# One layer of a graph network: gathering ahead by the whole ring, and joining strips of sums on VectorE

### What does this kernel compute?

```python
xn = layernorm(x)
summed = segment_sum(xn[src], dst, num_segments=12500)
counts = segment_sum(ones, dst, num_segments=12500)
agg = summed / maximum(counts, 1.0)[:, None]
gnn = relu(agg @ W_l.T + b_l + xn @ W_r.T) + xn
q, k = elu(xn @ wq + bq) + 1, elu(xn @ wk + bk) + 1     # 8 heads of 32
v = xn @ wv + bv
mix = per_head(q @ (k.T @ v) / (q @ k.sum(0) + 1e-6)) @ wo + bo
x1 = x + gnn + mix
out = x1 + layernorm(y + mixture(y))     # y = layernorm(x1), two of eight experts
```

### What was edited?

The gather may lead by all 8 batches, and the indices have two halves, one for each parity of the block. Batches are cut so that no strip ends inside one, and a strip is taken when its batch has been used. One-hot columns go by destination modulo 128, so that the overlapping halves of neighbouring strips lie on the same partitions: VectorE adds them and divides by the counts, and TensorE turns two sums of 128 nodes. Counts are one column: the one-hot is the stationary operand and a column of ones moves. The dense work hangs on the tiles in smaller pieces, and in another order.

```diff
 
-    BATCH = [(0, 4), (4, 8), (8, 12), (12, 17), (17, 21), (21, 25), (25, 29), (29, 34)]
+    BATCH = [(0, 4), (4, 8), (8, 13), (13, 17), (17, 21), (21, 25), (25, 30), (30, 34)]
     NBT = len(BATCH)
     SLOTS = TB // 2
-    AHEAD = 3
+    AHEAD = NBT
 
 
...
-                            in_offset=bass.IndirectOffsetOnAxis(ap=idxb[:, k:k + 1], axis=0))\
+                            in_offset=bass.IndirectOffsetOnAxis(ap=idxb[:, u * TB + k:u * TB + k + 1], axis=0))\
...
-            def indices(b, q):
+            def indices(b, q, u):
 
                 ks = batch_tiles(b, q)
                 if not ks:
                     return
-                if not is_int(b, 0):
-                    act.wait_ge(s[f"gathered{q}"], batch_gathers(b - 1, q))
-                nc.scalar.activation(idxb[:, ks[0]:ks[-1] + 1], idx[:, bass.ds(b * TB + ks[0], len(ks))], ACT.Copy)\
+                if not (isinstance(b, int) and b < 2):
+                    act.wait_ge(s[f"gathered{q}"], batch_gathers(b - 2, q))
+                nc.scalar.activation(idxb[:, u * TB + ks[0]:u * TB + ks[-1] + 1], idx[:, bass.ds(b * TB + ks[0], len(ks))], ACT.Copy)\
                     .then_inc(s["idx_ready"], 1)
...
-            def queries(d):
+            def queries(d, o):
                 pe.wait_ge(s["xt2_ready"], d + 1)
                 wait(pe, s["yt_ready"], d - 1)
-                for o in range(C):
-                    for c in range(C):
-                        ins = mm(pd[:, 1, o * BN:(o + 1) * BN], wq_s[:, c, o * P:(o + 1) * P],
-                                 xT2[:, c * BN:(c + 1) * BN], start=c == 0, stop=c == C - 1)
-                ins.then_inc(s["q_made"], 1)
-
-            def normalizers(d):
+                for c in range(C):
+                    ins = mm(pd[:, 1, o * BN:(o + 1) * BN], wq_s[:, c, o * P:(o + 1) * P],
+                             xT2[:, c * BN:(c + 1) * BN], start=c == 0, stop=c == C - 1)
+                if o == C - 1:
+                    ins.then_inc(s["q_made"], 1)
+
+            def normalizers(d, c):
                 pe.wait_ge(s["phq_made"], d + 1)
+                ins = mm(pd[:, 0, c * BN:(c + 1) * BN], KS_s[:, c, :], pq[:, c * BN:(c + 1) * BN],
+                         start=True, stop=True)
+                if c == C - 1:
+                    ins.then_inc(s["nrm_made"], 1)
+
+            def product(a, w, at, d, h):
                 for c in range(C):
-                    ins = mm(pd[:, 0, c * BN:(c + 1) * BN], KS_s[:, c, :], pq[:, c * BN:(c + 1) * BN],
-                             start=True, stop=True)
-                ins.then_inc(s["nrm_made"], 1)
-
-            def spread_counts(d, v):
-                pe.wait_ge(s["cnt_row"], d + 1)
-                mm(pc[:, v, BN:2 * BN], ones[0:1, :], rc[0:1, :], start=True, stop=True).then_inc(s["cnt_spread"], 1)
-
-            def products(d):
-
+                    ins = mm(pd[:, 2 + h, at:at + D], a[:, c * BN + h * P:c * BN + (h + 1) * P], w[:, c, :],
+                             start=a is xT2 and c == 0, stop=a is not xT2 and c == C - 1, skip_group_check=True)
+                return ins
+
+            def root_product(d, h):
                 wait(pe, s["x1_made"], d)
-                for a, w, at in ((xT2, wrT, 0), (pq, M_s, D), (aggS, wlT, 0)):
-                    if a is pq:
-                        pe.wait_ge(s["qhat_made"], d + 1)
-                    if a is aggS:
-                        pe.wait_ge(s["agg_taken"], d + 1)
-                    for h in range(2):
-                        for c in range(C):
-                            ins = mm(pd[:, 2 + h, at:at + D], a[:, c * BN + h * P:c * BN + (h + 1) * P], w[:, c, :],
-                                     start=a is xT2 and c == 0, stop=a is not xT2 and c == C - 1,
-                                     skip_group_check=True)
-                ins.then_inc(s["o_made"], 1)
+                product(xT2, wrT, 0, d, h)
+
+            def mixed_product(d, h):
+                pe.wait_ge(s["qhat_made"], d + 1)
+                product(pq, M_s, D, d, h)
+
+            def neighbour_product(d, h):
+                pe.wait_ge(s["agg_taken"], d + 1)
+                ins = product(aggS, wlT, 0, d, h)
+                if h == 1:
+                    ins.then_inc(s["o_made"], 1)
 
...
-            def strip_sums(b):
-                return [t for t in range(-1, NS) if not (is_int(b, NB - 1) and LO.index(STRIP * t) >= LAST)]
-
-            def join_strips(d, u):
-                sums = strip_sums(d)
-                pe.wait_ge(s["strip_taken"], NS * d + len(sums))
+            def turn_sums(d, u):
+
+                pe.wait_ge(s["strips_scaled"], d + 1)
                 wait(pe, s["nrm_eps"], d + 1)
-                for t in sums:
-                    c0, c1 = max(STRIP * t, 0), min(STRIP * t + P, BN)
+                for g in range(2):
                     for c in range(C):
-                        ins = mm(pd[:, 0, c * BN + c0:c * BN + c1], strips[:, (NS * u + t + 1) % KEPT, c * P:(c + 1) * P],
-                                 ident[:, c0 - STRIP * t:c1 - STRIP * t], start=t == -1 and c == 0, stop=t == sums[-1],
-                                 skip_group_check=True)
+                        ins = nc.tensor.transpose(pd[:, 0, c * BN + g * P:c * BN + (g + 1) * P],
+                                                  strips[:, NS * u + 2 * g + 1, c * P:(c + 1) * P], ident[:, :])
                 ins.then_inc(s["agg_made"], 1)
 
-            JOIN = 6
-            HOOKS = ((11, products, 1), (11, turn_xn, 0), (13, queries, 0), (22, normalizers, 0), (26, turn_y, 1))
+            DENSE = {1: (root_product, 0, 1), 2: (root_product, 1, 1), 3: (mixed_product, 0, 1),
+                     4: (mixed_product, 1, 1), 12: (neighbour_product, 0, 1), 13: (neighbour_product, 1, 1),
+                     16: (queries, 0, 0), 17: (queries, 1, 0), 24: (normalizers, 0, 0), 25: (normalizers, 1, 0)}
+            TURN_SUMS, TURN_X, TURN_Y = 9, 14, 27
+
+            def dense(b, k, u):
+                late = not is_int(b, 0)
+                if k == TURN_SUMS and late:
+                    turn_sums(b - 1, 1 - u)
+                if k == TURN_X:
+                    turn_xn(b)
+                if k == TURN_Y and late:
+                    turn_y(b - 1)
+                if k in DENSE:
+                    work, part, back = DENSE[k]
+                    if late or not back:
+                        work(b - back, part)
 
             def stage3(b, u):
                 if is_int(b, NB):
-                    spread_counts(b - 1, 1 - u)
-                    join_strips(b - 1, 1 - u)
-                    products(b - 1)
+                    for part in (root_product, mixed_product):
+                        for h in range(2):
+                            part(b - 1, h)
+                    turn_sums(b - 1, 1 - u)
+                    for h in range(2):
+                        neighbour_product(b - 1, h)
                     turn_y(b - 1)
                     return
                 last_block = is_int(b, NB - 1)
                 for q in range(NBT):
                     ks = batch_tiles(b, q)
                     for k in ks:
-                        if k == JOIN and not is_int(b, 0):
-                            spread_counts(b - 1, 1 - u)
-                            join_strips(b - 1, 1 - u)
-                        for at_tile, work, back in HOOKS:
-                            if k == at_tile and not (back and is_int(b, 0)):
-                                work(b - back)
+                        dense(b, k, u)
                         if k == ks[0]:
                             pe.wait_ge(s["oh_ready"], NBT * b + q + 1)
...
-                        ins = mm(pa[:, t % 2, :], oh[:, slot, :], msgs[:, k, :, :].rearrange("p s d -> p (s d)"),
-                                 start=begins, stop=ends, skip_group_check=True)
-                        if ends:
-                            ins.then_inc(s["strip_done"], 1)
-
-                        parts = []
-                        for db in (-1, 0, 1):
-                            c0, c1 = max(LO[k], db * BN), min(LO[k] + WIN, (db + 1) * BN)
-                            if c0 < c1 and not (db < 0 and is_int(b, 0)) and not (db > 0 and last_block):
-                                parts.append((db, c0 - db * BN, c1 - db * BN, c0 - LO[k]))
-                        for db, c0, c1, o0 in parts:
-                            v = (u + db) % 2
-                            first = (db == 1 and LO[k - 1] + WIN <= BN) or (is_int(b, 0) and k == 0)
-                            if db == 1 and first:
-                                wait(pe, s["agg_taken"], b)
-                            closing = (db == -1 and LO[k + 1] >= 0) or (last_block and k == LAST - 1)
-                            o1 = o0 + c1 - c0
-                            ins = mm(pc[0:1, v, c0:c1], ones_h[:, 0:1], oh[:, slot, o0:o1], start=first, stop=closing,
-                                     skip_group_check=True)
```

(82 more changed lines are left out.)

### Where does the old version spend its time?

The page is one execution under the profiler, slowest core; times in us unless marked ns, Lnnn a source line. Parts: engine busy times, 40 slices in busy tenths (PEclk is TensorE's granted clock), DMA queues, the critical chain, the costliest instruction groups (busy, mean ns, idle before and its releaser), DMA issues.

```text
span 3402.2 us, 38315 instructions
## 1 busy us (share of the span) xinstructions
PE 2545.4 (75%) x11532; PEld 1613.2 (47%) x11532; DVE 1724.8 (51%) x3502; ACT 779.9 (23%) x1810; POOL 2055.5 (60%) x1831
## 2 busy tenths in 40 slices
PE   7887677776676777666677777777676769999997
PEld 6663343333333343333343343333333348888886
DVE  7883444444444444444444444444444456666666
ACT  4551111111111111111111111111111125555554
POOL 5446666666666666666666666666666633444444
PEclk9996777776877776776776776776776779999999
DMA  4333333333333333333333333333333331221211
GB/s 139 102 98 93 105 103 100 106 102 101 105 102 101 105 103 101 105 103 101 104 104 101 103 103 101 104 103 101 104 104 101 105 101 44 68 68 62 74 56 58
DMA packets 192238, 327.01 MB, mean 96 GB/s; under 512 B 32703, under 2 KB 138216, under 8 KB 192200
## 3 DMA queue, kind: packets, MB, share of 16 engines
q0 software_dynamic: 80160, 219.14, 22.7%
q1 hardware_dynamic: 111624, 107.01, 10.0%
q10 hardware_dynamic: 416, 0.39, 0.1%
HBM read 275.21 MB, written 51.20 MB: 96 GB/s over the span
## 4 chain that ended last, share of the span: by engine, by line
PE 24%; issue 20%; DVE 17%; POOL 15%; another core or an unknown queue 13%; DMA 8%; ACT 2%; POOLq 1%; DVEq 1%; SPq 0%; ACTq 0%
POOL ring L643 8%; PE pa L1076 7%; PE pd L1015 6%; PE pd L1042 5%; DMA ring<-xn_table,idxb 5%; DVE work L1396 3%; DVE ohh L1334 3%; PE pc L1093 2%; POOL work L672 2%; POOL work L655 2%; POOL work L657 2%; DVE bst L1184 1%; DMA work<-x_rows 1%; PE pc L1003 1%
## 5 line engine op out<-in xcount | busy, mean ns | idle before, releaser
L643 POOL DMA_INDIRECT ring<-xn_table,idxb x1661 | 1672.0, 1007 | 822.7 <-issue 666.2
L1076 PE MATMUL pa<-ring,ohh 128*128 128x512 f16 x1661 | 811.3, 488 | 616.5 <-DMA ring<-xn_table,idxb 400.3
L1354 DVE TENSOR_REDUCE ring<-pa 128x256 f32<-128x512 f32 x196 | 135.5, 691 | 892.0 <-remote 461.7
L1076 PEld LDWEIGHTS pa<-ring,ohh 128*128 128x128 f16 x1661 | 174.2, 105 | 757.7 <-issue 624.6
L1093 PEld LDWEIGHTS pc<-ohh,ones_h 128*1 128x1 f16 x2045 | 133.7, 80 | 578.8 <-issue 578.8
L1093 PE MATMUL pc<-ohh,ones_h 128*1 128x128 f16 (+1 forms) x2045 | 395.0, 227 | 0.0
L1136 PE MATMUL pd<-parts 128*128 128x256 f32 (+1 forms) x1568 | 315.4, 284 | 34.0 <-DVE parts L1524 34.0
L1136 PEld LDWEIGHTS pd<-parts 128*128 128x128 f32 (+1 forms) x1568 | 254.0, 188 | 51.7 <-DVE parts L1524 44.7
L1334 DVE TENSOR_TENSOR ohh<-iota_f,edges 128x512 f16<-128x512 f32 (+1 forms) x391 | 272.0, 716 | 0.9 <-issue 0.9
L1042 PEld LDWEIGHTS pd<-ident,ring 128*128 128x128 f32 x976 | 205.8, 323 | 31.6 <-issue 31.6
L1136 PE MATMUL pd<-W_lo_t,parts 128*128 128x256 f32 x784 | 220.4, 281 | 0.0
(11 more groups left out here) (188 smaller groups left out, 3804.1 us busy)
## 6 DMA issues: line engine op xcount, KB each, us to landing
ring<-xn_table,idxb POOLq DMA_INDIRECT x1661
yT<-in_x SPq DMA_DIRECT2D x24, 512.0 KB, 4.1
xn_table<-ring SPq DMA_DIRECT2D x24, 512.0 KB, 4.8
work<-in_x SPq DMA_DIRECT2D x48, 256.0 KB
x_rows<-work SPq DMA_DIRECT2D x48, 256.0 KB
y_rows<-work SPq DMA_DIRECT2D x48, 256.0 KB
work<-y_rows SPq DMA_DIRECT2D x24, 512.0 KB, 4.3
work<-x_rows SPq DMA_DIRECT2D x24, 512.0 KB, 4.0
```

The source lines that it names most:

```text
L643: pool.indirect_dma_start(out=msgs[:, k, :, :].rearrange("p s d -> p (s d)"), out_offset=None, in_=xn_table[:, :], in_offset=bass.Indirect ...
L1076: ins = mm(pa[:, t % 2, :], oh[:, slot, :], msgs[:, k, :, :].rearrange("p s d -> p (s d)"), start=begins, stop=ends, skip_group_check=True)
L1354: V.tensor_reduce(strips[:, (NS * u + t + 1) % KEPT, :], pa[:, t % 2, :].rearrange("p (s d) -> p d s", s=PARTS), AX.X, ALU.add)\
```

### How long did it take before?

| What | Before |
| --- | --- |
| Time, median of 3 runs | 3398.79 us (3398.31 to 3400.44) |
| Profiled execution, its own time | 3403.71 us |
| Span of its profile | 3402.2 us |
| TensorE matmul busy | 2545.4 us (75%) |
| TensorE weight load busy | 1613.2 us (47%) |
| VectorE busy | 1724.8 us (51%) |
| ScalarE busy | 779.9 us (23%) |
| GpSimd busy | 2055.5 us (60%) |
| Mean granted clock of TensorE | 0.79 |

### Did it help?

The kernel now needs 9.2% more time.

The changed kernel took 3709.83 us (median of 8 runs) against 3399.05 us before: a ratio of 1.0916, 95% interval 1.0904 to 1.0928. The forecast was 3045 us.

What follows compares the result with a forecast made beforehand. GpSimd's gathers were to bound the loop at 43.7 us a block instead of 50.98; 7.3 us saved times 48.9 blocks is 357 us, less a few microseconds at the loop's ends, giving 3045 us from 3399.05, range 3000 to 3150.

Steps and rivals of the forecast that it cites:

- So gathers alone should set the pace: Aggregation loop: after the change GpSimd's gathers alone bound a block, at 42.6 to 44.4 us; 43.7 us was taken.
- do not hold it back: Aggregation loop: with indices in two halves, they would not hold back a gather leading by the whole ring; no separate size.
- The rest is waiting for TensorE to hand batches back: GpSimd's 50.98 us block: beyond 42.6 us of gathers, it waits for TensorE, 3.66 us at one place, through the three-batch lead.
- Without the gather wait and the join, the TensorE circle would be about: TensorE in the aggregation loop: 51.0 us a block less 9.3 and 4.0 gives 37.7 us, under GpSimd's 42.6.
- The danger that was named: Aggregation loop: added VectorE work ahead of later one-hots; 1 us more a block would give 3448 us; chance of slower 0.03.
- the 4.0 us a block that the sum gave them: TensorE in the aggregation loop: 4.0 us a block subtracted for the join of strips taken off TensorE.

### Why was the prediction wrong?

**The main cause.** The longer lead made the kernel slower, and not the work that was moved. With the lead put back to three batches and all else as changed, the kernel came to 1.0092 times the time before, against 1.0916 with the lead of eight; the old kernel with the long lead alone took 1.1407 times. The lead lets GpSimd issue up to 30 gathers without a pause, and in such a run TensorE's signals reach the other engines many microseconds after its instructions end: in the block shown, 17.4 us at the first strip and 7.6 us at the turned sums. The steps behind them (copy, products, statistics, normalised rows) slip, and on ScalarE the next index copies stand at the end of that chain. So GpSimd runs out of indices and stops for 9.2 us a block, after 5.4 us for a batch that TensorE had finished over 20 us earlier. 42.6 us of gathers became a block of 57.4 us.

**"So gathers alone should set the pace", at 42.6 to 44.4 us a block.** This step failed. The cost of a gather was right, 1.25 us also after the change, and GpSimd does set the block; but its two stops, 14.7 us, were not in the sum. The prediction held that indices in two halves "do not hold it back". Two halves remove the wait for the buffer; the copies still stood in ScalarE's order behind work of the block before. With the copies moved to the head of the block, and nothing else, the ratio fell from 1.0916 to 0.9922.

**"The rest is waiting for TensorE to hand batches back", in GpSimd's block of 50.98 us.** This premise was misread as well. The prediction put GpSimd's stop of 3.66 us a block down to the lead of three batches. But TensorE had ended the batch that this stop waits for 5.8 us before GpSimd stopped; only its signal was missing. A longer lead does not cure such a wait: with a lead of eight GpSimd still stopped for 5.4 us, for a batch finished over 20 us earlier.

**"Without the gather wait and the join, the TensorE circle would be about" 37.7 us a block.** The sum took waits off a block as if the rest kept its length. The gather wait did go and the joins shrank to 53.3 us in all, but the same unbroken gathers that ended the one wait made the other: in 187 us of the loop, VectorE's waits for strips with no engine named as releaser grew from 24.2 to 67.4 us, and those that the profile calls "issue" from 5.3 to 21.8 us. The trace before had the warning, ScalarE taking transposes 9.3 us after their end, when a run of gathers had just stopped. The sum left it in as a fixed part of the block.

**The lateness goes with the unbroken run.** When GpSimd, with the lead still at eight, rested after every second batch until its rows had landed, VectorE started 0.04 us after TensorE's count where it had started 17.4 us after it, GpSimd waited for no indices, and the kernel got faster, 1.0316 against 1.0916, by added waits. In 39 blocks VectorE took the first strip 0.04 us after its count each time, against 19.5 us (median) in the changed kernel.

**The danger that was named**, VectorE's added work ahead of the one-hots, was not it: TensorE's wait for one-hots fell from 14.1 to 5.7 us in 187 us. At a lead of three all the other parts together cost 0.9% instead of winning the 4.0 us a block that the sum gave them; TensorE then waits for gathered rows again, 56.1 us in 187 us, against 34.2 us before.

**What stays open.** What makes TensorE's signals late is not shown. VectorE's and ScalarE's are not late: in the same kernel they are recorded within 0.01 us of their instruction's end. The rests break the run of gathers and also let all its rows land, and no run tells which of the two helps. The waits also end in two ways: in one block the first strip was taken while the gathers still ran, in the next only after they stopped. The signals' times are recorded, but the profile models the ends of matmuls, so it does not quite tell a late signal from a late end; but after the count that ended at 1553.27 us ten later matmuls of tiles had begun by 1555.26, 15 us before VectorE moved. The Trainium skill, Perfetto Trace Analysis, section "Summary: the profiler window per engine type", says that the end reported for TensorE is an estimate; no run here shows the true ends. The Trainium skill, VectorE: DVE Perf Modes, section "The TRN2 errata — SBUF-src ops pay a fixed extra latency per instruction", warns that completion signals of one engine at a high rate can deadlock another, and that they should be spaced. Nothing here deadlocked, the rests space GpSimd's gathers and not the signals of an engine, and no run shows whether the two are related. One cost that rides along was not separated either: after a wait of 7.05 us, until the turned sums were copied, TensorE ran the eight products behind them in 4.1 us at a granted clock of 0.50, the lower level of 1.2 GHz, while before the change 24 such products took 5.4 us at 1.00. By these rows that is an estimated 2.3 us a block.

### What carries over to other kernels?

Before a wait is removed because "the other engine could run ahead", look for waits in the trace whose releaser is unknown and whose producer ended long before, and see which engine stops when they end; a throttle may be what lets signals through. When a lead is lengthened, follow everything that the leading engine consumes, here its index copies, back to the place in program order where it is made, and move that ahead as well. To test whether an unbroken run does harm, add rests to it: a kernel that gets faster by a wait settles more than one that gets faster by less work.

### What was not expected of the hardware?

A run of back-to-back indirect gathers on GpSimd, 1.25 us each, goes with late signals from TensorE to VectorE, ScalarE and GpSimd, while VectorE's and ScalarE's own signals stay within 0.01 us: 9.3 us at 14.7 us into a run of 17 gathers, 17.4 us at 13.2 us into one of 30, and 0.04 us where runs were 8 or 9 gathers long, with rests of 2.6 us between them.
